# Adjacency layers with inputs laid out ahead: no turning on the chip, every slice split in two

## The edit

The host now lays `x`, `adj`, `h` and the output out in the order of the tiles (`kernel()`). A step's 2 MB are one run of 16 KB per partition, with columns on partitions: half of the partitions are loaded by SyncE's queue, half by POOL's. DVE's transposes are gone, and all slices are split, with no float32 products. ACT casts four slices in one instruction; DVE subtracts the high from the loaded slice in place, and POOL computes nothing in the batches. A slot of the ring (four, before three) comes free when its lows have been multiplied. High buffers are three, before two. The residual x is read from its high and low instead of being loaded again, and the stored part is added by DVE (`sum_last`), where PE added it through the identity.

```diff
-RING = 3
-SLOTS = 4
-HIGHS = 2
+RING = 4
+HIGHS = 3
...
-            def turn(n):
...
+            def lower(n):
+                q, part = slot(n)
+                dve.wait_ge(high_ready, n + 1)
+                nc.vector.tensor_tensor(low[:, q, part, :], adj_in[:, q, part, :],
+                                        high[n % HIGHS][:, :, :].bitcast(F32), ALU.subtract).then_inc(low_ready, 1)
...
+            def add_x(e):
...
+                nc.vector.tensor_tensor(to, to, parts[:, :, 0, :].bitcast(F32), ALU.add).then_inc(x_high_added, 1)
+                dve.wait_ge(x_high_added, e + 1)
+                nc.vector.tensor_tensor(to, to, parts[:, :, 1, :].bitcast(F32), ALU.add).then_inc(x_added, 1)
...
+            def sum_last(f):
...
+                nc.vector.tensor_tensor(last_acc[f % 2][:, :], acc[bank(v)][:, :], part_in[f % PARTS][:, :],
+                                        ALU.add).then_inc(last_summed, 1)
...
             def heighten(n):
...
+                elif n % PER_CHUNK == 0:
+                    count = n // PER_CHUNK // RING + (q > 0)
+                    act.wait_ge(adj_loaded[q], 16 * count)
+                    act.wait_ge(adj_loaded_sw[q], 16 * count)
...
+                nc.scalar.copy(high[n % HIGHS][:, :, :], adj_in[:, q, part, :]).then_inc(high_ready, 1)
...
         @block.gpsimd
...
+            def load_adj(q):
+                pool.dma_start(adj_in[HALF:P, q % RING, :, :], adj_of(q)[HALF:P]).then_inc(adj_loaded_sw[q % RING], 16)
...
             for n in range(TOTAL):
-                lower(n)
...
+                if n % PER_CHUNK == PER_CHUNK - 1 and n // PER_CHUNK + RING < LOADS:
+                    pool.wait_ge(multiplied, n + 1)
+                    load_adj(n // PER_CHUNK + RING)
                 beside(n)
...
             def highs(n):
...
-                if has_full(n):
-                    for to, (fulls, split), begins_here, _ in here:
-                        nc.tensor.matmul(to, fulls[k], turned[t][:, 0, :], start=begins_here, stop=False)
-                if visits[v][0] == LAST and n == end_batch[v] - 1:
-                    add_part(v)
...
+                for s in range(BATCH):
+                    for to, split, begins_here, _ in targets(n):
...
+    laid = {
+        "x": inputs["x"].reshape(n // CHUNK, SLICES, P, f).transpose(0, 2, 1, 3),
+        "adj": inputs["adj"].reshape(n // ROWS, ROWS, n // CHUNK, SLICES, P).transpose(0, 2, 4, 3, 1),
+        "L0_gnn_h": inputs["L0_gnn_h"].reshape(n // ROWS, TILES, P, f).transpose(0, 2, 1, 3),
+    }
```

More of the change, by code:

```diff
@@ L36 @@
 EVACUATE = 2
[L37 to L47, removed]
+ADD_X = 5
+LAST_COLUMN = 5
+ADD_H = 6
+STATS = 7
+NORMALISE = 8
+TURN_BACK = 10
+PART = 11
+BIAS = 12
+SPLIT_Y = 13
+STORE_PART = 12
+LOAD_H = 15
+SPACING = 9
 MID_SUM = 2
@@ L52 @@
 MID_NEXT = 6
-LAST_ROWS = 2
+LAST_SUM = 2
+LAST_ROWS = 3
 LAST_STATS = 5
@@ L58 @@
 LAST_STORE = 7
-BY_SP = 10
 FIRST, MID, LAST = range(3)
-BANKS = 5
+BANKS = 6
 MID_BANK = 4
@@ L87, in plan @@
     light = list(range(1, chunks))
-    steps += [(2, c, False) for c in light] + [(3, c, False) for c in light[:3]] + [(2, 0, True)]
-    steps += [(3, c, False) for c in light[3:]] + [(3, 0, True)]
+    steps += [(2, c, False) for c in light] + [(3, c, False) for c in light[:4]] + [(2, 0, True)]
+    steps += [(3, c, False) for c in light[4:]] + [(3, 0, True)]
     for i in range(2, chunks):
@@ L123, in bass_adj_resnorm @@
 def bass_adj_resnorm(nc, x, adj, h, w, b, out):
[L124 to L128, removed]
+    CHUNKS, _, _, F = x.shape
+    BLOCKS = h.shape[0]
+    assert F == P and adj.shape == (BLOCKS, CHUNKS, P, SLICES, ROWS)
+    HALF = P // 2
     visits, steps = plan(CHUNKS)
@@ L169, in bass_adj_resnorm @@
     last_bank, bank_before = {}, {}
-    free = [(0, (FIRST, BLOCKS - 2)), (MID_BANK, (MID, len(ended[MID]) - 1)), (2, (PART, BLOCKS - 2)),
-            (1, (FIRST, BLOCKS - 1)), (3, (PART, BLOCKS - 1))]
+    free = [(BANKS - 1, None), (0, (FIRST, BLOCKS - 2)), (MID_BANK, (MID, len(ended[MID]) - 1)),
+            (2, (PART, BLOCKS - 2)), (1, (FIRST, BLOCKS - 1)), (3, (PART, BLOCKS - 1))]
     for n, (v, _, k, _) in enumerate(batches):
@@ L187, in new_x @@
         return c if n % (2 * PER_CHUNK) == 1 and c < CHUNKS else None
[L191 to L215, removed]
     part_d = nc.dram_tensor("part_scratch", (BLOCKS, P, ROWS), F32).ap()
-    xt_v, ht_v, outt_v = tiled(x), tiled(h), tiled(out)
     with ExitStack() as ctx:
@@ L233, in bass_adj_resnorm @@
         YC = CHUNKS - 1
-        y_bytes = YC * SPLITS * 2 * F * 4
-        slot_bytes = BATCH * ROWS * 4
+        y_bytes = YC * SLICES * 2 * F * 4
+        x_bytes = CHUNKS * SLICES * 2 * F * 4
+        ring_bytes = RING * SLICES * ROWS * 4
         at = (nc.sbuf_base + 31) // 32 * 32
[L237 to L240, removed]
+        x_at = at + y_bytes + ring_bytes
+        sb("slab", [P, (y_bytes + ring_bytes + x_bytes) // 4])
+        y_split = nc.alloc_sbuf_tensor_at("y_split", [P, YC * SLICES, 2, F], F32R, offset=at)
         x_raw = nc.alloc_sbuf_tensor_at("x_raw", [P, CHUNKS, SLICES, F], F32, offset=at)
[L243 to L256, removed]
+        adj_in = nc.alloc_sbuf_tensor_at("adj_in", [P, RING, SLICES, ROWS], F32, offset=at + y_bytes)
+        low = nc.alloc_sbuf_tensor_at("low", [P, RING, SLICES, ROWS], F32R, offset=at + y_bytes)
+        x_split = nc.alloc_sbuf_tensor_at("x_split", [P, CHUNKS * SLICES, 2, F], F32R, offset=x_at)
         tiles_at = x_at + x_bytes // CHUNKS
@@ L310, in y_of, with slot @@
         def y_of(c):
[L312 to L316, removed]
-        def x_of(c):
-            return (x_full[:, c, :], x_full2[:, c, :]), x_split[:, c * SPLITS:(c + 1) * SPLITS, :, :]
+            return y_split[:, c * SLICES:(c + 1) * SLICES, :, :] if c < YC else x_of(0)
+        def x_of(c):
+            return x_split[:, c * SLICES:(c + 1) * SLICES, :, :]
+        def slot(n):
+            k = n % PER_CHUNK
+            return n // PER_CHUNK % RING, slice(k * BATCH, (k + 1) * BATCH)
+        first_loaded = [sem(f"first_loaded{k}") for k in range(PER_CHUNK)]
         adj_loaded = [sem(f"adj_loaded{s}") for s in range(RING)]
-        first_loaded = [sem(f"first_loaded{k}") for k in range(PER_CHUNK)]
+        adj_loaded_sw = [sem(f"adj_loaded_sw{s}") for s in range(RING)]
         x_loaded = [sem(f"x_loaded{c}") for c in range(CHUNKS)]
@@ L384, in bass_adj_resnorm, with adj_of @@
         out_stored = [sem(f"out_stored{t}") for t in range(2)]
-        out_stored_sp = [sem(f"out_stored_sp{t}") for t in range(2)]
-        def load_adj(eng, quads, q):
+        def adj_of(q):
             v, c, _ = steps[q]
[L389 to L406, removed]
+            return adj[place(v), c]
         block = ctx.enter_context(nc.Block())
@@ L411, in _, with load_first, load_x @@
         def _(sp):
[L412 to L424, removed]
+            def load_adj(q):
+                sp.dma_start(adj_in[0:HALF, q % RING, :, :], adj_of(q)[0:HALF]).then_inc(adj_loaded[q % RING], 16)
+            def load_first(k):
+                part = slice(k * BATCH, (k + 1) * BATCH)
+                sp.dma_start(adj_in[:, 0, part, :], adj_of(0)[:, part, :]).then_inc(first_loaded[k], 16)
+            def load_x(c):
+                sp.dma_start(x_raw[:, c, :, :], x[c]).then_inc(x_loaded[c], 16)
+            load_x(0)
+            load_first(0)
+            load_first(1)
+            load_adj(1)
+            load_x(1)
+            load_adj(2)
+            load_adj(3)
             sp.dma_start(w_sb[:, :], w).then_inc(const_loaded, 16)
@@ L427, in _ @@
             for n in range(TOTAL):
[L428 to L438, removed]
+                if n % PER_CHUNK == PER_CHUNK - 1 and n // PER_CHUNK + RING < LOADS:
+                    if new_x(n - 2) and new_x(n - 2) + 1 < CHUNKS:
+                        load_x(new_x(n - 2) + 1)
+                    sp.wait_ge(multiplied, n + 1)
+                    load_adj(n // PER_CHUNK + RING)
             for t in range(2):
-                sp.wait_ge(out_stored[t], LOAD * (BY_SP // 2))
-                sp.wait_ge(out_stored_sp[t], LOAD * ((BLOCKS - BY_SP) // 2))
+                sp.wait_ge(out_stored[t], 16 * (BLOCKS // 2))
         @block.vector
@@ L478, in add_residual, with low_of_x @@
-            def add_residual(e):
-                dve.wait_ge(resid_loaded, LOAD * (e + 1))
+            def low_of_x(c):
+                dve.wait_ge(x_high, c + 1)
+                split = x_of(c)
+                nc.vector.tensor_tensor(split[:, :, 1, :], x_raw[:, c, :, :],
+                                        split[:, :, 0, :].bitcast(F32), ALU.subtract).then_inc(x_low, 1)
+            def lower(n):
[3 more added lines that the diff above has]
+                                        high[n % HIGHS][:, :, :].bitcast(F32), ALU.subtract).then_inc(low_ready, 1)
@@ new lines, in add_x @@
+            def add_x(e):
+                _, i, half = visits[ended[FIRST][e]]
```

(168 more changed lines are left out.)

118 lines of the change are left out of this document (25 added, 93 removed).

## The program it belongs to

```python
x = _layernorm(x + 0.9 * (adj @ x) + 0.1 * h)
fc = x @ W + b
d = adj.sum(axis=1)
s = 1 / (sqrt(d) + 1e-8)
x = _layernorm(x + (adj * s[:, None] * s[None, :]) @ fc)
```

## Where the time went without the edit

| | us |
|---|---|
| median of 3 runs | 1590.93 (1586.42 to 1592.96) |
| profiled execution | 1589.9, span 1588.1 |
| PE busy | 1535.6 (97%) |
| DVE busy | 1278.5 (81%) |
| ACT busy | 825.9 (52%) |
| POOL busy | 1305.9 (82%) |

### Profiler output for the unedited kernel

How to read it: one execution, slowest core, us unless ns; L and a number is a source line. 1 busy time by engine, 2 the same in 40 slices (tenths; PEclk the granted TensorE clock), 3 DMA queues, 4 the chain that set the end, 5 groups by cost and what they waited for, 6 DMA issues and landing times.

```text
span 1588.1 us, 18490 instructions
## 1 busy us (share of the span) xinstructions
PE 1535.6 (97%) x6166; PEld 1134.5 (71%) x6166; DVE 1278.5 (81%) x1612; ACT 825.9 (52%) x1308; POOL 1305.9 (82%) x632
## 2 busy tenths in 40 slices
PE   4899899999999999999999999999999999999997
PEld 2566677777777777777777777777777777766564
DVE  4788888788897878777688879787877887888886
ACT  4765555454554444444454446454544544556566
POOL 5999999887887777767678878787876887899997
PEclk9999999999999999999999999999999999999999
DMA  9999999999999999899899999999999999999995
GB/s 283 327 320 309 301 330 313 297 295 299 266 272 282 255 244 257 234 244 229 238 250 301 298 278 286 293 303 263 277 297 257 278 283 269 302 347 347 342 321 152
DMA packets 446270, 450.17 MB, mean 283 GB/s; under 512 B 17248, under 2 KB 440416, under 8 KB 446176
## 3 DMA queue, kind: packets, MB, share of 16 engines
q1 hardware_dynamic: 220352, 213.54, 49.7%
q10 hardware_dynamic: 216608, 211.84, 47.5%
q0 software_dynamic: 9216, 23.61, 4.9%
HBM read 438.44 MB, written 10.49 MB: 283 GB/s over the span
## 4 chain that ended last, share of the span: by engine, by line
PE 74%; DMA 10%; POOL 8%; DVE 3%; ACT 3%; issue 1%; ACTq 1%; DVEq 0%
PE acc L931 40%; PE acc L943 20%; PE acc L921 12%; POOL low L767 6%; DMA adj_in<-in_adj_dram 5%; DMA x_raw<-in_x_dram 4%; DVE turned L468 2%; POOL out_dram L820 1%; ACT x_raw L599 1%; PE nat L978 1%; ACT high L618 1%; ACTq L393 1%; DVE x_sum L447 1%; PE nat L952 0%; PE side L970 0%
## 5 line engine op out<-in xcount | busy, mean ns | idle before, releaser
L767 POOL TENSOR_TENSOR low<-turned,high 128x1024 fp32r<-128x1024 f32 (+1 forms) x400 | 1174.2, 2956 | 253.0 <-ACT high L618 250.0
L468 DVE STREAM_TRANSPOSE turned<-adj_in 128x1536 f32<-128x1536 f32 (+1 forms) x400 | 744.1, 1860 | 214.3 <-PE acc L943 179.5
L618 ACT CAST high<-turned 128x1024 fp32r<-128x1024 f32 (+1 forms) x400 | 506.5, 1266 | 697.9 <-PE acc L931 387.3
L931 PE MATMUL acc<-high,x_split 128*128 128x512 f32 x1900 | 613.4, 437 | 16.1 <-ACT high L618 16.1
L931 PEld LDWEIGHTS acc<-high,x_split 128*128 128x128 f32 x1900 | 360.0, 191 | 184.9 <-issue 79.1
L931 PE MATMUL acc<-high,y_split 128*128 128x512 f32 x1536 | 462.9, 410 | 0.5 <-ACT high L618 0.3
L931 PEld LDWEIGHTS acc<-high,y_split 128*128 128x128 f32 x1536 | 287.7, 188 | 93.3 <-issue 30.4
L943 PE MATMUL acc<-low,x_split 128*128 128x512 f32 x950 | 311.5, 393 | 7.6 <-POOL low L767 7.5
L943 PE MATMUL acc<-low,y_split 128*128 128x512 f32 x768 | 257.4, 391 | 2.5 <-POOL low L767 2.5
L475 DVE STREAM_TRANSPOSE turned_ps<-adj_in 128x512 f32<-128x512 f32 x326 | 233.7, 717 | 8.7
L454 DVE TENSOR_TENSOR low<-turned_ps,high 128x512 fp32r<-128x512 f32 x326 | 213.3, 654 | 20.3 <-ACT high L621 20.3
(11 more groups left out here) (75 smaller groups left out, 496.5 us busy)
## 6 DMA issues: line engine op xcount, KB each, us to landing
adj_in<-in_adj_dram SPq DMA_DIRECT2D x398, 512.0 KB, 8.8
adj_in<-in_adj_dram ACTq DMA_DIRECT2D x398, 512.0 KB, 10.3
part_scratch<-normed POOLq DMA_DIRECT2D x19, 256.0 KB, 6.0
resid<-in_x_dram POOLq DMA_DIRECT2D x64, 64.0 KB, 3.8
h_in<-in_L_gnn_h_dram POOLq DMA_DIRECT2D x64, 64.0 KB, 6.5
part_in<-part_scratch POOLq DMA_DIRECT2D x16, 256.0 KB, 6.8
out_dram<-normed POOLq DMA_DIRECT2D x40, 64.0 KB, 5.7
x_raw<-in_x_dram SPq DMA_DIRECT2D x16, 128.0 KB, 11.2
```

The costliest lines, as they stand in the source:

```text
L468: nc.vector.transpose(turned[t][:, 0:m, :].rearrange("p s (g r) -> p s g r", r=QUAD), view[:, k * BATCH:k * BATCH + m, :, :]).then_inc(tur ...
L618: nc.scalar.copy(high[n % HIGHS][:, 0:s1 - s0, :], turned[t][:, s0:s1, :]).then_inc(high_ready, 1)
L767: nc.gpsimd.tensor_tensor(low[t][:, s0:s1, :], turned[t][:, s0:s1, :], high[n % HIGHS][:, 0:s1 - s0, :].bitcast(F32), ALU.subtract).then_i ...
L931: last = nc.tensor.matmul(to, split[:, k * BATCH + s - 1, u, :], high[n % HIGHS][:, s - s0, :], start=False, stop=False)
```

## A guess before measuring

The prediction took TensorE to bound the kernel: 1591 - 72 = 1519 us, with some 10 us gained from waits for POOL and perhaps 10 us taken back by DVE; it stated 1507 us, range 1470 to 1545.

## Measured

Slower: a run takes 26.8% more time than it did.

The kernel took 2020.89 us (median, 2004.49 to 2037.65) against 1589.88 us before: ratio 1.2677, 95% interval 1.2594 to 1.276. The ratio leaves out the longest of the four runs, which was over 1.5% above the shortest and counts as a slow one. The prediction was 1507 us.

A forecast was written before the change was run, and what follows sets the result against it.

The forecast's parts named there:

- Matmul sum: On TensorE, 330 float32 pairs split into three float32r matmuls save 58 us, dropping 16 stored-part pairs 14 us: about 72 us.
- TensorE's waits for POOL: Waits of 10.0 us for lows of adj and 12.6 us for x's first low lose their cause: some 10 us gain.
- the 10 us that it gave back for the last stage: In the last stage, 16 blocks' statistics, near 2.8 us each, join 64 batches; DVE may set the pace, costing 10 us.
- DMA must give ... 384 GB/s ... longer runs should help: At the start and in the last stage, DMA must give 1 MB per 2.73 us; before, at most 347 GB/s.
- the 274 GB/s that it cites as enough for the middle: In the middle, loads need far less than 384 GB/s, as 274 GB/s fed it before.
- The losing side: If both queues don't exceed about 270 GB/s (POOL's queue, later slots), 438 MB take 1620 us; slower has chance 0.04.
- Both stay under the ... 2.73 us of a one-target batch: DVE's 2.2 to 2.4 us subtract and ACT's cast of about 1.9 us stay under a batch's twelve 0.227 us matmuls.

## Afterwards

### Why the prediction was wrong

The forecast was 1507 us, and the kernel took 2021 us. The main cause is the place where the loads of `adj` land: each is 1 MB in 16 KB packets, onto one half of the partitions. With the same bytes, queues and waits, but each load cut by slices and spread over all 128 partitions, the kernel took 1667.1 us: 354 us less, where the change was 431 us slower than the kernel before. The DMA's rate while it worked went from 232 to 379 GB/s.

- **Matmul sum: right in size; the match of the total is partly luck.** The forecast priced whole-slice float32 products at 0.86 us and the three float32r matmuls in their place at 0.227 us each, 72 us less with the stored parts, and counted some 10 us more from TensorE's waits for POOL. The kernel after starts a float32r matmul every 0.227 us as well. With the loads on all partitions, x asked for one block earlier and the casts one batch ahead, the kernel took 1504.4 us, 0.9465 of the kernel before (0.9445 to 0.9485). TensorE's busy time there is 1449.7 us against 1535.6, 86 us less and not 72 (the other 14 were not traced), and its waits did not shrink: 44.2 us in all against 44.6, with 11.5 us at the start for the first cast where 12.6 went to POOL. Nor do the forecast's terms add up to its total: 1591 - 72 - 10 is 1509, or 1519 with the 10 us that it gave back for the last stage, and 1507 is neither. It was the time of a kernel whose matmuls are fed.

- **"DMA must give ... 384 GB/s ... longer runs should help": the step that failed.** The forecast saw that loads had to come at 384 GB/s at the start and in the last stage, against at most 347 before, and hoped for it from longer runs. It took the rate from the length of a run and did not ask which partitions a load covers. What came was 232 GB/s. A 16 KB packet took 1131 ns (median) on halves and 611 ns on all partitions, so its length alone was not the trouble; and with both halves issued by SyncE alone one run still took 1984.7 us at 232 GB/s, so POOL's queue was not either. That slots come free later was not it: cutting the loads by slices left that as it was. The rows before gave a sign that the forecast did not weigh: from 300 to 600 us the packets already took 1.03 of the DMA engines' time at the 274 GB/s that it cites as enough for the middle, so nothing there showed room for 384. The Trainium skill, page "SBUF — State Buffer", section "Door 1: The DMA port swizzle", says that partitions 0 to 63 reach no more of the memory's DMA ports than 0 to 31, eight of sixteen, and gives 196 GB/s for 0 to 63 against 328 for all at 1 MiB. The Trainium skill, page "DMA: Bandwidth & Descriptors", section "Rules for kernel authors", adds that two loads to disjoint halves share the same engines and gain nothing. The traces agree in direction: 232 GB/s with halves in 16 KB packets, 379 with all partitions. The quarters of the kernel before, 348 GB/s from two queues, do not fit a rate that goes by the ports of a single load: see the next point.

- **Why parts of the partitions did no such harm before.** The kernel before filled quarters from two queues in 1 KB packets, at a median of 53 ns each or 19.3 GB/s an engine (17.4 by the mean), against 14.5 for 16 KB on halves, and reached 348 GB/s from 1420 to 1460 us. With halves loaded slice by slice, in packets of 2 and 4 KB, one run took 1788.6 us. So how a load is cut weighs on halves; with loads over all 128 partitions the kernel took 1667.1 us with 8 KB and with 16 KB packets. Whether it is the packet's length or the load's size that weighs, 128 KB in place of 1 MB, was not separated, and why it weighs stays open. That long packets keep several engines on one port at once is a reading of this and not shown; quarters with 16 KB packets were not tried.

- **The losing side was named, with too small a chance.** The forecast's way to a slower kernel had both queues at no more than 270 GB/s, 1620 us, and it gave "slower" 0.04. The condition came true, and lower, 232; its reasons (POOL's queue, the later slot) were the wrong ones.

- **"Both stay under the ... 2.73 us of a one-target batch": right in size, wrong as an argument.** The forecast held DVE's subtract and ACT's cast, each by itself, against the time of a batch's matmuls. The subtract took 2.29 us, the cast 1.91. But the lows (what is left of a slice behind its cast) moved from POOL to DVE, behind ACT's cast, and ACT waits for DVE's small work before it casts again. At such places in the last stage the two engines work by turns, 5.95 us from one cast to the next. The prediction gave this stage 10 us. Casting one batch ahead of the small work took the kernel, with the loads on all partitions and x earlier, from 1622.9 to 1504.4 us: 118 us, 64 of them in the last stage.

- **Left out: when x is asked for.** In the kernel after, a block of x is asked for some three batches, 8 us of matmuls, before DVE needs it; it landed after 18.3 us (median) there, and after 8.6 us with the loads of `adj` on all partitions. With x issued one block earlier, 1667.1 became 1622.9 us: 44 us.

Thus 1590 + 354 + 44 + 118 - 85 = 2021; each step was measured on top of the one before it, so the sizes hold for this order, and the last term is what the change was worth with the three edits in. The granted clock follows: 0.76 from 100 to 300 us, where PE was busy for 108 of 200 us, between its levels of 1.2 and 2.4 GHz; 0.97 there in the kernel with all three edits, at 191 busy us.

### What to carry to other kernels

Where a change re-lays a load, price the load by the partitions that it lands on and the way it is cut, together, from a row with both. A longer run was no gain by itself (1667.1 us with 8 KB and with 16 KB), and loads over all 128 partitions came 1.6 times as fast here as halves (379 and 232 GB/s). When work moves to another engine, draw the order in which the engines wait for each other, since two engines that are busy for about half of the time (DVE 53%, ACT 44% here) and hand work to and fro can still set the pace. A forecast by the busiest engine is the time of a kernel whose inputs arrive; list what must arrive, and when each is asked for.

### What the runs showed of the hardware that was not expected

- A packet of 16 KB of `adj` took 1131 ns (median) on half of the partitions and 611 ns on all, in two kernels that differ in how a step is dealt to two queues: as a half of 1 MB from each, or as one load of 2 MB from either in turn.
- By the median packet an engine's rate was 19.3 GB/s on quarters with 1 KB, and on halves 16.3, 17.7 and 14.5 GB/s with 2, 4 and 16 KB; on all partitions it stood at 26.5 and 26.8 GB/s with 8 and 16 KB.
- One core moved 399 GB/s in its best slice in the kernel with all three edits; the page of the kernel before has 347 at most.
